# A cross-attention and mixture-of-experts kernel: loads, key/value bias and key preparation of its front arranged anew

## The chip, the cores and the metric

One core of one Trainium2 chip runs the whole program. The metric is the device time in microseconds from launch to end, the median of several executions. The profile's own times count from the start of its span.

## What is computed

The input is `x` of 2048 tokens by 256 (8 x 256 tokens) and a context of 512 keys by 256. Layer 0 is cross-attention and a routed feed-forward, each behind a layer norm and with a residual:

```python
q = (x @ Wq + bq).reshape(1, B * N, H, hd)          # H = 16 heads of 16
kv = (cond @ Wkv + bkv).reshape(1, -1, 2, H, hd)    # all 512 keys for all tokens
q = _fq_sym(q * scale, axis=-1)                     # int8 steps per token and head
k = _fq_sym(k, axis=-1)                             # per key and head
v = _fq_sym(v, axis=2)                              # per column over all keys
attn = _fq_unsigned(softmax(q @ k^T), axis=-1)      # 255 levels
out = (attn @ v) @ Wp + bp
x = x + out
# feed-forward: 8 experts, one per token by the router's argmax
g, u = bitlinear(xf, wg[e]), bitlinear(xf, wu[e])
y = bitlinear(square(relu(g)) * u, wd[e])           # bitlinear: weights ternary by mean |w|, inputs int8 per token
```

The weights of an expert become -1, 0 or 1 after a division by the mean of their absolute values. So each of the 24 expert matrices (8 experts, 3 matrices of 256 x 256) needs an absolute sum before it can be rounded.

## The kernel before

The program is written by hand for each engine: five blocks (SP, ACT, POOL, DVE, PE), each a fixed order of instructions that wait on semaphores. There is no planner; the order in a block is the order on the engine, and an instruction that waits holds up all that stand behind it.

The 2048 tokens are 16 tiles of 128. The main loop (`tile_work`, once for each engine) goes tile by tile in 8 units, one for each pair of heads; counted through from tile 0 they are numbered here as pairs 0, 1, 2 and so on. A pair needs scores on PE (L1339), the maximum on DVE (L893), a bias on POOL (L686, L690), the exponentials on ACT (L558), a transpose by DMA (SP, L418) and the product with the values on PE (L1357). Beside it, a tile's later stages (projection, routing, gate/up, down) run one to four tiles behind.

In front of the loop stands the front, which the change is about:

- SP loads, in this order, the biases broadcast to 65 rows (L394), `x_ln` of tile 0, `wkv_sb` whole, `x_ln` of tile 1, `wp_raw`, the router, `x_res` of two tiles, and after `ln1` of tile 0 `x_ln` of tile 2 (L395 to L403). ACT issues `ctxT` and `wq_sb` and, behind a wait for `ctxT` and `wkv_sb` (L486), the eight expert loads of 768 KB (L488).
- Biases enter a product as three bfloat16 parts (a rounded value, the rounded rest, the rest of that) on rows 0, 32 and 64 of `bias3`, multiplied by `ones_b` (`add_bias`, L1293). DVE splits the key/value part (L831 to L843), ACT and POOL the part of the query and the output projection (L572 to L582, L704, L708).
- PE makes the keys (L1300, into `scores[0]`), transposes the first layer norm (L1306), makes the values and the queries, then transposes the keys (L1388) and queries.
- DVE makes the layer norm statistics of tiles 0 and 1 (`first_stats`, `first_aggregate`), then for each half of the keys: `key_max`, `key_step`, `key_inverse`, `key_rounded`, `key_value`, and three bfloat16 parts with two rests between them (`key_part_0` to `key_part_2`, L926 to L970). The two halves are interleaved with the query's steps. Then come the values (L1002 to L1015) and the first two maxima.
- ACT copies the transposed norm out, does its bias parts and, between them, 15 absolute sums (`weights_abs`, L491, experts 0 to 4). It copies the four blocks of keys (L586) and the queries out. Then the first exponentials start.
- POOL fills `probs` (L647), completes `ident`, clears and fills small tiles, and makes the reciprocal roots (`first_rstd`, L658, L660).

DVE does the other nine absolute sums (L1029): two ahead of tile 0, the rest in its first five units. At pair 5 PE adds up all sums (L1533), and from pair 6 on POOL scales two matrices in each pair, DVE and ACT round one each one pair later (`W_FROM`, `W_EACH`). The first gate/up product (tile 0, at pair 19) waits for all 24.

Of the kernel before, what the change touches and what calls it, by code (L numbers as in the profile page):

```python
# [19 lines left out]
def cross_attention_moe(nc, x, ctx_t, wq, wkv, wp, biases, router, w_experts, out):  # L20
# [23 lines left out]
    ABS_COUNTS = (2, 2, 2, 1, 1, 1)  # L44
    WP_AT = 6
    W_FROM, W_EACH = 6, 2
# [10 lines left out]
    with ctx:  # L57
# [18 lines left out]
        bias_row = sb("bias_row", [BIAS_ROWS, 4 * D], fp32)  # L76
        bias_r1 = sb("bias_r1", [BIAS_ROWS, 4 * D], fp32)
        bias_hi = sb("bias_hi", [BIAS_ROWS, 4 * D], bf16)
        bias_mid = sb("bias_mid", [BIAS_ROWS, 4 * D], bf16)
        bias3 = sb("bias3", [P, 4 * D], bf16)  # L80
# [117 lines left out]
        got_kv = sem("got_kv")  # L198
# [6 lines left out]
        q_rep_set = sem("q_rep_set")  # L205
        idents_ready = sem("idents_ready")
        ones_ready = sem("ones_ready")
        kv_bias_cleared = sem("kv_bias_cleared")
        qp_bias_cleared = sem("qp_bias_cleared")
        qp_bias_rest = sem("qp_bias_rest")  # L210
        kv_bias_chain = sem("kv_bias_chain")
        kv_bias_ready = sem("kv_bias_ready")
# [90 lines left out]
        KV, QP = slice(0, 2 * D), slice(2 * D, 4 * D)  # L303
# [83 lines left out]
        def _(sp):  # L387
# [14 lines left out]
            after(sp, ln1_done, (None, 0))  # L402
            load(x_ln, x_ln_in, (None, 2))  # L403
# [63 lines left out]
        def raw(n):  # L467

            return w_raw[:, :, n // 3, n % 3, :]

        def made(n):

            m, e = n % 3, n // 3
            return gu_w[:, :, e, m, :] if m < 2 else dn_w[:, :, e, :]
# [4 lines left out]

        @block.scalar  # L480
        def _(act):
            act.dma_start(ctxT[:, :, :], ctx_t.rearrange("(c p) k -> p c k", p=P)).then_inc(got_kv, 16)
# [3 lines left out]
            act.wait_ge(got_kv, 32)  # L486
            for e in range(EXPERTS):
# [3 lines left out]
            def weights_abs(e):  # L491

                act.wait_ge(got_experts[e], 16)
                for m in range(3):
                    if 3 * e + m:
                        act.wait_ge(w_abs_ready, 3 * e + m)
# [87 lines left out]
            for k in range(KC):  # L584
                act.wait_ge(kT_psum, k + 1)
                nc.scalar.activation(kT[:, :, k * P:(k + 1) * P], key_banks[k], ACT.Copy).then_inc(kT_ready, 1)  # L586
                if k == 1:
                    weights_abs(3)
# [1017 lines left out]
```

## Time and profile before

| | |
|---|---|
| Median of 3 runs | 378.49 us (376.79 to 380.61) |
| The profiled execution | 377.72 us |
| Its span | 375.9 us |
| Busy share of the span: PE, DVE, ACT, POOL | 85%, 84%, 78%, 45% |
| First exponential (end of the front) | 34.65 us |
| HBM read, written | 12.33 MB, 2.10 MB |

The span is what the profiler saw of the program; 1.8 us of the time lie around it. Busy shares are means over the whole span; the front must be read from its own rows. In the page's 40 slices of 9.4 us, ACT stands at 1 and 3 tenths in the first two and at 9 in the next, DVE at 4 and 7, then 9.

How the views are read: the timeline lists instructions by start, with their length and, in brackets, the idle time of the engine before them and what ended it. "x8" means eight instructions merged into one row. SPq and ACTq are the issue of a DMA. The chain of waits lists what the end hung on, piece by piece, in order of time.

### The profile page before, as it was taken

To read this page: it belongs to the slowest core of one execution; us is meant where nothing else is said; L and a number is where in the kernel's file an instruction comes from. 1 tells how busy PE (TensorE), PEld (TensorE's weight loads), DVE (VectorE), ACT (ScalarE), POOL (GpSimd) and SP (SyncE) were. 2 spreads that over 40 slices of the span, in tenths; PEclk is the share of its full clock that TensorE was granted. 3 is DMA by queue.
4 is the path that set the end of the run, shared out by engine and by line. 5 is a ranking of instruction groups with operands and counts; after the bars stand their busy time and mean duration, and the time that the engine had idled before them with its cause. 6 is when DMAs were issued, how large, how long until landed. Compare 5 with 4: busy or idle time off the path is not lost.

```text
span 375.9 us, 8981 instructions
## 1 busy us (share of the span) xinstructions
PE 318.6 (85%) x2482; PEld 178.8 (48%) x2482; DVE 316.6 (84%) x705; ACT 293.3 (78%) x710; POOL 168.5 (45%) x506
## 2 busy tenths in 40 slices
PE   0955699799999998989899999999998999995964
PEld 0642244354445454545445554555554545554632
DVE  4797988998978999999999899989999999984641
ACT  1399699989878888989888889897989899983220
POOL 6220448873433535354535353535354545342322
PEclk9975555659688999999999899989999999896998
DMA  7991667657776687887866757675777687863000
GB/s 244 340 352 31 111 130 114 135 114 121 138 109 120 124 138 145 146 140 154 142 133 128 150 119 149 132 152 114 143 150 148 136 134 127 165 129 70 23 21 28
DMA packets 155746, 50.72 MB, mean 135 GB/s; under 512 B 146429, under 2 KB 153085, under 8 KB 155710
## 3 DMA queue, kind: packets, MB, share of 16 engines
q1 hardware_dynamic: 152990, 43.22, 60.3%
q10 hardware_dynamic: 2720, 7.08, 5.2%
q8 instruction: 15, 0.25, 0.3%
q14 instruction: 21, 0.17, 0.1%
HBM read 12.33 MB, written 2.10 MB: 38 GB/s over the span
## 4 chain that ended last, share of the span: by engine, by line
PE 25%; ACT 20%; DVE 16%; issue 15%; DMA 9%; POOL 5%; SPq 5%; ACTq 2%; DVEq 1%; POOLq 0%
ACT probs L558 14%; DVE s_max L893 10%; DMA probsT<-probs 7%; PE scores L1339 6%; SPq L418 3%; PE heads_out L1357 3%; POOL nb L686 3%; PE ffn L1462 2%; PE back L1429 2%; ACT w_scratch L497 2%; PE ffn L1417 2%; PE front L1313 2%; DMA wkv_sb<-in_wkv 2%; POOL nb L690 2%; ACTq L488 2%
## 5 line engine op out<-in xcount | busy, mean ns | idle before, releaser
L558 ACT ACTIVATE probs<-scores,nb,q_scale 128x512 uint8<-128x512 f32 x256 | 196.9, 778 | 36.6 <-POOL nb L690 35.9
L893 DVE TENSOR_REDUCE s_max<-scores 128x2 f32<-128x1024 f32 x128 | 155.4, 1215 | 22.6 <-PE scores L1339 21.9
L1339 PE MATMUL scores<-kT,qT 48*128 48x512 bf16 x256 | 88.1, 433 | 21.1 <-ACT probs L558 16.3
L686 POOL TENSOR_TENSOR nb<-s_max,q_nscale 128x2 f32<-128x2 f32 x128 | 32.9, 257 | 144.6 <-DVE s_max L893 127.1
L1339 PEld LDWEIGHTS scores<-kT,qT 48*128 48x128 bf16 x256 | 21.0, 94 | 80.0 <-ACT probs L558 55.7
L1417 PE MATMUL ffn<-gu_w,am 128*128 128x512 bf16 x224 | 58.1, 383 | 0.0
L1357 PEld LDWEIGHTS heads_out<-V,probsT 128*128 128x128 f16 x1024 | 37.5, 98 | 35.4 <-issue 23.1
L558 ACT ACTIVATION_READ_ACCUMULATOR probs<-scores,nb,q_scale 128x1 f32 x256 | 51.3, 200 | 0.0
L1357 PE MATMUL heads_out<-V,probsT 128*128 128x16 f16 x1024 | 46.3, 172 | 5.0 <-DMA probsT<-probs 4.9
L1462 PE MATMUL ffn<-dn_w,hm 128*128 128x256 bf16 x256 | 40.3, 299 | 2.7 <-DVE hm L1137 2.7
L690 POOL TENSOR_TENSOR nb<-nb,ln_levels 128x2 f32<-128x2 f32 x128 | 36.2, 283 | 10.0
L1462 PEld LDWEIGHTS ffn<-dn_w,hm 128*128 128x128 bf16 x256 | 24.8, 106 | 13.4 <-issue 6.5
L1417 PEld LDWEIGHTS ffn<-gu_w,am 128*128 128x128 bf16 x224 | 19.4, 99 | 19.3 <-issue 4.3
L1137 DVE TENSOR_TENSOR hm<-maskT,hT 128x1024 bf16<-128x1024 bf16 x32 | 21.6, 682 | 5.0 <-issue 2.9
L1137 DVE TENSOR_TENSOR am<-maskT,aT 128x1024 bf16<-128x1024 bf16 x32 | 21.8, 682 | 3.8 <-ACT maskT L502 3.8
L1313 PE MATMUL front<-wq_sb,lnT 128*128 128x256 f32 x64 | 24.4, 476 | 0.0
L1429 PE MATMUL back<-wp_sb,attnT 128*128 128x256 f32 x64 | 19.7, 437 | 0.0
L667 POOL TENSOR_SCALAR h_q<-h,h_mul 128x256 int16<-128x256 f32 x16 | 12.7, 795 | 13.8 <-DVE h_mul L1166 12.9
L660 POOL TENSOR_TENSOR rstd<-var,minus_half 128x1 f32<-128x1 f32 x32 | 17.6, 551 | 2.5
L502 ACT ACTIVATE qT<-front 128x1024 bf16<-128x1024 bf16 x16 | 16.3, 1018 | 0.7 <-PE front L1323 0.7
L502 ACT ACTIVATE lnT<-front 128x256 f32<-128x256 f32 x16 | 6.3, 393 | 12.1 <-issue 12.1
L502 ACT ACTIVATE maskT<-back 128x1024 bf16<-128x1024 bf16 x14 | 14.4, 1027 | 0.6 <-PE back L1446 0.2
(164 smaller groups left out, 491.6 us busy)
## 6 DMA issues: line engine op xcount, KB each, us to landing
w_raw<-in_w_experts ACTq DMA_DIRECT2D x8, 768.0 KB, 10.4
x_ln<-in_x SPq DMA_DIRECT2D x16, 128.0 KB, 2.3
x_res<-in_x SPq DMA_DIRECT2D x16, 128.0 KB, 2.7
probsT<-probs SPq DMA_TRANSPOSE x128, 3.1
out_x<-y SPq DMA_DIRECT2D x16, 128.0 KB, 1.9
ctxT<-in_ctx_t ACTq DMA_DIRECT2D x1, 512.0 KB, 5.6
wkv_sb<-in_wkv SPq DMA_DIRECT2D x1, 512.0 KB, 7.1
bias_row<-in_biases SPq DMA_DIRECT2D x1, 260.0 KB
```

The lines of the kernel that those rows point to most:

```text
L502: nc.scalar.activation(to, bank, func).then_inc(done.sem, 1)
L558: nc.scalar.activation(low[:, j, :, 0], scores[i][:, j, :], ACT.Exp, bias=nb[:, i, j:j + 1], scale=q_scale[:, parity(t), hd:hd + 1], accum ...
L686: nc.gpsimd.tensor_tensor(nb0[:, i, :], s_max[:, i, :], q_nscale[:, parity(t), 2 * pair:2 * pair + 2], ALU.mult) \
L690: nc.gpsimd.tensor_tensor(nb[:, i, :], nb0[:, i, :], ln_levels[:, :], ALU.add) \
L893: nc.vector.tensor_reduce(s_max[:, pair % 2, :], scores[pair % 2][:, :, :], axis=AX.X, op=ALU.max) \
L1137: nc.vector.tensor_tensor(to[:, c, :, :], maskT[:, tile_slot(t, 4), :, :], src[:, c, :].unsqueeze(1).broadcast_to([P, EXPERTS, P]), ALU.mu ...
L1313: ins = nc.tensor.matmul(front[:, 0:D], lnT1[:, c, :], wq_sb[:, c, :], start=False, stop=(c == DC - 1))
L1339: last = nc.tensor.matmul(scores[pair % 2][:, j, :], qT[r, parity(t), pair, :], kT[r, pair, :], start=True, stop=True)
L1357: last = nc.tensor.matmul(heads_out[:, hd * HD:(hd + 1) * HD], probsT[:, pair % RING, j * KC + k, :], V[:, k, hd * HD:(hd + 1) * HD], star ...
L1417: last = nc.tensor.matmul(gate_bank(t), am[:, c, e, :], gu_w[:, c, e, :, :].rearrange("p a n -> p (a n)"), start=(i == 0), stop=(i == DC * ...
L1429: nc.tensor.matmul(back[:, 0:D], attnT[:, c, :], wp_sb[:, c, :], start=False, stop=False)
L1462: last = nc.tensor.matmul(ffn[:, 0:D], hm[:, c, e, :], dn_w[:, c, e, :], start=(i == 0), stop=(i == DC * EXPERTS - 1))
```

## The change

Loads (SP and ACT). `wkv_sb` is loaded in two halves, the keys' and the values', each with its own semaphore. The biases of key and value are one row (`bias_kv`, 2 KB); the rest is broadcast to 65 rows as before. SP now loads experts 0, 2 and 4, ACT the other five, without the wait for `wkv_sb`. `x_ln` of tile 1 stands behind expert 0.

```diff
-            sp.dma_start(bias_row[:, :], biases.broadcast_to([BIAS_ROWS, 4 * D])).then_inc(got_bias, 16)
             load(x_ln, x_ln_in, (None, 0))
-            sp.dma_start(wkv_sb[:, :, :], wkv.rearrange("(c p) n -> p c n", p=P)).then_inc(got_kv, 16)
+            load_wkv(K_HALF, got_k)
+            sp.dma_start(bias_row[:, :], biases[:, QP].broadcast_to([BIAS_ROWS, 2 * D])).then_inc(got_bias, 16)
+            sp.dma_start(bias_kv[:, :], biases[:, 0:2 * D]).then_inc(got_kv_bias, 16)
+            load_wkv(V_HALF, got_v)
+            load_experts(0)
             load(x_ln, x_ln_in, (None, 1))
+            load_experts(2)
+            after(sp, ln1_done, (None, 0))
+            load(x_ln, x_ln_in, (None, 2))
+            load_experts(4)
             sp.dma_start(wp_raw[:, :, :], wp.rearrange("(c p) n -> p c n", p=P)).then_inc(got_wp, 16)
...
-            act.wait_ge(got_kv, 32)
-            for e in range(EXPERTS):
+            for e in (1, 3, 5, 6, 7):
                 act.dma_start(w_raw[:, :, e, :, :], ...
```

PE. It first runs 11 products of a tile of ones with itself. The bias of keys and values is a float32 product of one row of ones with `bias_kv`, added behind the others. Queries now come before values, and the transposes of the queries between those of the two key halves.

```diff
+            pe.wait_ge(ones_b_ready, 1)
+            for i in range(WARM_UP):
+                nc.tensor.matmul(ffn[:, :], ones_b[:, 0:P], ones_b[:, :], start=True, stop=True)
             pe.wait_ge(ones_ready, 1)
-            pe.wait_ge(kv_bias_ready, 3)
-            pe.wait_ge(got_kv, 32)
+            pe.wait_ge(got_k, 32)
+            pe.wait_ge(got_kv_bias, 16)
             for k in range(KC):
-                add_bias(k_psum_v[:, k, :], 0)
                 product(k_psum_v[:, k, :], ...
-                        biased=True).then_inc(k_psum, 1)
+                        more=True)
+                nc.tensor.matmul(k_psum_v[:, k, :], ones[0:1, :], bias_kv[0:1, 0:D], start=False, stop=True) \
+                    .then_inc(k_psum, 1)
```

ACT. Its order in the front becomes: bias part 0, layer norm copy, two bias parts, one absolute sum, then key parts with single sums between them, key and query copies, and seven sums at the end. Five more sums go into the first five units of tile 0.

```diff
+            act.wait_ge(qp_bias_cleared, 1)
+            bias_part(0, 1, bias_hi)
+            first_norm_out((None, 0))
+            bias_part(32, 3, bias_mid)
+            bias_part(64, 4, bias_row)
+            weights_abs(0)
+            key_part(0, 0)
+            weights_abs(1)
+            key_part(1, 0)
+            key_part(0, 1)
+            key_part(2, 0)
+            weights_abs(2)
+            key_part(1, 1)
+            keys_out(0)
+            keys_out(1)
+            key_part(2, 1)
             queries_out((None, 0))
-            for e in range(4, ABS_SPLIT):
-                weights_abs(e)
+            keys_out(2)
+            keys_out(3)
+            for n in range(3, ABS_IN_FRONT):
+                weights_abs(n)
             act.wait_ge(probs_set, RING // 2)
             exps((None, 0), 0)
...
                     exps(t, u + 1)
+                    if number(t) == 0 and ABS_IN_FRONT + u < 3 * ABS_SPLIT:
+                        weights_abs(ABS_IN_FRONT + u)
```

POOL. The two fills of `probs` move from its start to behind `first_rstd` of tile 1; its two bias subtractions and some clearing go to DVE or away.

DVE. The key/value splitting goes. DVE clears and fills the small tiles at its start and splits the query and projection bias around the first norm (two casts, two subtractions; before, these were ACT's and POOL's). Statistics of tile 1 still stand ahead of `key_max(0)`. The three `key_part` casts of each half are gone to ACT:

```diff
             key_max(0)
             key_step(0)
             key_inverse(0)
             key_rounded(0)
+            key_value(0)
             key_max(1)
             key_step(1)
-            key_value(0)
             key_inverse(1)
-            key_part_0(0)
+            key_rest_0(0)
             key_rounded(1)
-            key_rest_0(0)
-            key_part_1(0)
             key_value(1)
             key_rest_1(0)
-            key_part_0(1)
-            key_part_2(0)
+            query_steps((None, 0))
             key_rest_0(1)
-            query_steps((None, 0))
-            key_part_1(1)
             query_inverse((None, 0))
+            query_scaled((None, 0))
             key_rest_1(1)
-            query_scaled((None, 0))
-            key_part_2(1)
             query_rounded((None, 0))
```

DVE's nine absolute sums all go into tile 0: two in its first unit, one in each of the others.

Weights. `W_FROM` goes from 6 to 9: the sums are added up at pair 8 and rounding begins at pair 9. Gates and ups of all experts are rounded first, then the downs; the first gate/up product waits for the first 16 matrices, the first down product for all.

## Rows read from the trace of the kernel before

**Rows 1.** Chain of waits to the first exponential: start us, length us, what.
```profile
1.68 7.10 DMA wkv_sb<-in_wkv
...
27.77 0.73 ACT w_scratch L497 x2
...
30.06 1.01 ACT kT L586
...
34.65 1.54 ACT probs L558 x3
```

**Rows 2.** Timeline, ACT's and DVE's queue: start, length, engine, line, what, forms.
```profile
8.81 6.44 ACTq L488 DMA_DIRECT2D w_raw<-in_w_experts  x8
...
15.57 0.62 ACT L572 ACTIVATE bias_hi<-bias_row 65x512 bf16<-65x512 f32 x1
...
35.05 1.27 DVE L1029 TENSOR_REDUCE w_abs<-w_raw 128x1 f32<-128x512 f32 x2
```

**Rows 3.** Windows, tiles 0 to 2: stretch, length, busy us by engine, clock, DMA.
```profile
34.60:53.20 18.60, 14.28 (x78) 5.98 (x79) 17.38 (x33) 14.16 (x35) 6.09 (x23) 0.50 0.55 106
53.20:72.50 19.30, 16.81 (x107) 7.77 (x105) 16.25 (x32) 18.37 (x45) 16.24 (x39) 0.59 0.68 118
72.50:92.30 19.80, 19.29 (x135) 10.59 (x134) 17.45 (x35) 17.63 (x42) 12.02 (x33) 0.67 0.60 117
```

The busy columns stand in the order PE, PEld, DVE, ACT, POOL; the last three are granted clock, DMA share and GB/s.

**Rows 4.** Windows of 2 us in the front, same columns.
```profile
2.00:4.00 2.00, 0.00 (x0) 0.00 (x0) 0.00 (x0) 1.22 (x2) 2.00 (x2) 1.00 0.67 196
4.00:6.00 2.00, 0.00 (x0) 0.00 (x0) 0.77 (x1) 0.00 (x0) 1.97 (x5) 1.00 1.03 352
6.00:8.00 2.00, 0.00 (x0) 0.00 (x0) 1.93 (x4) 0.00 (x0) 0.47 (x2) 1.00 1.06 383
8.00:10.00 2.00, 0.29 (x2) 0.32 (x3) 1.87 (x5) 0.00 (x0) 0.00 (x0) 1.00 1.18 270
...
16.00:18.00 2.00, 2.00 (x7) 0.93 (x6) 1.85 (x4) 1.94 (x5) 1.15 (x1) 1.00 1.04 405
```

**Rows 5.** Two loads: issue in the timeline, then KB and us from issue to landing.
```profile
1.22 0.49 ACTq L483 DMA_DIRECT2D wq_sb<-in_wq  x1
...
2.65 0.74 SPq L398 DMA_DIRECT2D wp_raw<-in_wp  x1
...
wq_sb<-in_wq ACTq DMA_DIRECT2D x1, 256.0 KB, 6.4
wp_raw<-in_wp SPq DMA_DIRECT2D x1, 256.0 KB, 7.2
```

**Rows 6.** Timeline, PE, key products and the bias products ahead of them.
```profile
9.88 1.92 PE L1300 MATMUL scores<-wkv_sb,ctxT 128*128 128x256 f32 x4
...
13.94 0.30 PE L1295 MATMUL scores<-bias,ones_b 128*128 128x256 bf16 x1
14.07 1.03 PE L1300 MATMUL scores<-wkv_sb,ctxT 128*128 128x256 f32 x4
...
14.94 0.27 PE L1295 MATMUL scores<-bias,ones_b 128*128 128x256 bf16 x1
```

**Rows 7.** Timeline, DVE: norm statistics of tile 0 and the start of the key chain.
```profile
9.64 0.43 DVE L847 BATCH_NORM_STATS2 bn<-x_ln 128x6 f32<-128x256 f32 x1
...
10.38 0.17 DVE L898 MEMSET ones<- 128x128 f32 x1
...
13.75 0.69 DVE L926 TENSOR_REDUCE k_max<-scores 128x32 f32<-128x512 f32 x1 [1.29 <-PE scores L1300]
...
14.48 0.18 DVE L931 TENSOR_SCALAR k_step<-k_max 128x32 f32<-128x32 f32 x1
...
15.08 0.69 DVE L940 TENSOR_TENSOR k_i<-scores,k_inv 128x512 int16<-128x512 f32 x1
```

**Rows 8.** Timeline, DVE's casts of the bias beside POOL's fills.
```profile
0.73 3.55 POOL L647 MEMSET probs<- 128x2048 f16 x2 [0.29 <-POOLq L1596]
...
5.23 1.52 DVE L831 CAST bias_hi<-bias_row 65x512 bf16<-65x512 f32 x1 [3.88 <-DMA bias_row<-in_biases]
5.27 0.95 POOL L653 MEMSET k_rep<- 128x1024 bf16 x1
...
7.70 0.42 DVE L837 CAST bias_mid<-bias_r 65x512 bf16<-65x512 f32 x1
```

More of the change, by code:

```diff
@@ L584, in _, with bias_part, key_part @@
-            for k in range(KC):
+            def bias_part(row, ready, source):
+                act.wait_ge(qp_bias_chain, ready)
+                nc.scalar.activation(bias3[row:row + 1, :], source[row:row + 1, :], ACT.Copy).then_inc(qp_bias_ready, 1)
+            def key_part(j, i):
+                act.wait_ge(k_chain[i], 5 + 2 * j)
+                ins = nc.scalar.activation(part(j, i), heads_of((k_q, k_r1, k_s)[j], i), ACT.Copy)
+                ins.then_inc(k_rep_ready if j == PARTS - 1 else k_chain[i], 1)
@@ L645, in _ @@
         def _(pool):
-            for i in range(RING // 2):
-                nc.gpsimd.memset(probs[:, 2 * i:2 * i + 2, :, :], OFFSET).then_inc(probs_set, 1)
             pool.wait_ge(zero_ready, 1)
@@ L1173, in tile_work @@
                     maxima(t, u + 2)
[L1174 to L1177 removed]
+                    if number(t) == 0:
+                        weights_abs(3 * ABS_SPLIT + u)
+                        if u == 0:
+                            weights_abs(3 * EXPERTS - 1)
                     if u == 0:
@@ L1295, in add_bias, with product @@
                 nc.tensor.matmul(to, ones_b[:, 0:P], bias3[:, which * D:(which + 1) * D], start=True, stop=False)
-            def product(to, lhs, rhs, biased=False):
+            def product(to, lhs, rhs, more=False):
                 for c in range(DC):
-                    last = nc.tensor.matmul(to, lhs(c), rhs(c), start=(c == 0 and not biased), stop=(c == DC - 1))
+                    last = nc.tensor.matmul(to, lhs(c), rhs(c), start=(c == 0), stop=(c == DC - 1 and not more))
                 return last
@@ L1373, in _ @@
                     turn_norm((None, 0), front, ln1, ln1_done, lnT1_psum)
-            for c in range(DC):
-                nc.tensor.matmul(scores[1][:, c, :], bias3[:, D + c * P:D + (c + 1) * P], ones_b[:, :],
-                                 start=True, stop=False)
-                product(scores[1][:, c, :], lambda i: wkv_sb[:, i, D + c * P:D + (c + 1) * P],
-                        lambda i: ctxT[:, i, :], biased=True).then_inc(v_psum, 1)
             pe.wait_ge(got_wq, 16)
@@ L1382, in _, with turn_keys @@
                 queries((None, 0), c)
-            for k in range(KC):
+            pe.wait_ge(got_v, 16)
+            for c in range(DC):
+                product(scores[1][:, c, :], lambda i: wkv_sb[:, i, D + c * P:D + (c + 1) * P],
+                        lambda i: ctxT[:, i, :], more=True)
+                nc.tensor.matmul(scores[1][:, c, :], bias_kv[0:1, D + c * P:D + (c + 1) * P],
+                                 ones[0:1, :].unsqueeze(1).broadcast_to([1, KC, P]), start=False, stop=True) \
+                    .then_inc(v_psum, 1)
+            def turn_keys(k):
                 pe.wait_ge(k_rep_ready, k // 2 + 1)
+                if k == 0:
+                    pe.wait_ge(k_rep_set, 1)
                 if k == 3:
@@ L1528, in tile_work @@
                             queries(ahead2, 0)
[L1529 removed]
+                    if t[0] is None and 8 * t[1] + u == W_FROM - 1:
                         pe.wait_ge(w_abs_ready, 3 * ABS_SPLIT)
```

196 lines of the change are left out of this document (83 added, 113 removed).

## Prediction

> **What bounds the kernel now.** I read the chain of waits first, over the time up to the first exponential. It begins with the load of `wkv_sb`, passes to ACT at 8.79 us, and from there nearly every piece to the first exponential at 34.65 us is ACT's or waits for ACT [rows 1]. The timeline says why: ACT issues the eight expert loads from 8.81 to 15.25 us, and only then copies `lnT1` out and begins the query bias and the 15 absolute sums [rows 2]. So the front costs 34.65 us, and ACT is its bound. The windows by tile come next: tiles 0, 1 and 2 last 18.6, 19.3 and 19.8 us. In tile 0 DVE is busy 17.38 us and ACT 14.16; in tile 1 ACT is busy 18.37 of 19.30; in tile 2 PE 19.29 of 19.80 [rows 3]. Nothing behind tile 2 is touched, so the change can act in three ways: it moves the first exponential, lengthens tile 0, or shifts the weight work by three pairs.
>
> **When the inputs land.** Four terms settle this, all in the KB of the page (1.024 kB).
>
> Rate: by 8 us (196 + 352 + 383) x 2 = 1862 kB have moved; with the expert loads under way it is 405 GB/s [rows 4]. I use 402.
>
> Lag: `wp_raw`, issued at 2.65 us, lands 7.2 us later, at 9.85 [rows 5]. By then ACT's 768 KB and SP's 1284 KB have moved, 2101 kB, which the windows reach at 8 + 239/270 = 8.9 us. So a load is reported 1.0 us behind its last bytes.
>
> Share of the queues: `wq_sb` lands at 1.22 + 6.4 = 7.6 us [rows 5], so its bytes were through at 6.6, when 1096 + 0.6 x 383 = 1330 kB had moved. 786 kB of it was ACT's; SP had 0.41.
>
> Place in the queue: the new order puts 128 (`x_ln` 0) + 256 (keys' half) + 130 + 2 (biases) + 256 (values' half) + 768 (expert 0) ahead of `x_ln` 1, 1668 KB with its own 128. ACT's queue is never empty meanwhile: its five expert loads no longer wait for `wkv_sb`, and ACT has issued them by about 8 us (from 3.2 us, at 6.44/8 = 0.8 each) [rows 2]. SP issues `x_ln` 2 and expert 4 behind `ln1` of tile 0, near 8.5 us, while experts 0 and 2 are still in its queue, so no engine runs dry. By the same sums all loads, `wp`, router and `x_res` at the end, are in by 26 us, and the first of those is wanted in pair 6 of tile 0.
>
> At a share of 0.41 for the first 772 KB and one half for the rest, 3675 KB = 3763 kB move first: 8 + 1901/402 + 1.0 = 13.7 us. Shared evenly throughout it is 12.9. The same sums put the key/value bias, the last input of the key product, at 7.5 us.
>
> **PE.** The key products ran at two speeds: four pieces in 1.92 us at 9.88, just after PE's first work, and in 1.03 at 14.07 [rows 6]. The granted clock reads 1.00 (the 2.4 GHz level) in both stretches [rows 4], so here the durations tell: PE had been idle until 9.7 us and busy since. Eleven products on the constant fill the wait from 1.2 us. The float32 bias product is not in this trace; between 0.27 (the bf16 one it replaces) and 0.51 us (half of four float32 pieces) I take 0.51, since type and width are the same. Two key chunks then end at 7.5 + 2 x 1.54 = 10.6 us at the fast level, 13.3 at the slow one. Both are before 14.4, when DVE can look at them.
>
> **DVE.** `first_stats` and `first_aggregate` of tile 1 stand ahead of `key_max(0)` in DVE's program. Today `x_ln` 1 is early and they cost nothing; in the new order all of the key chain is queued behind this wait. With L the landing of `x_ln` 1, `key_max(0)` starts at L + 0.74 (9.64 to 10.38), ends its rounding 2.02 us later (13.75 to 15.77) and its value, an operation of the same size, 0.7 us after that [rows 7]: L + 3.45.
>
> **ACT from there.** The six key parts move to ACT: DVE's copies took 0.42 us; ACT's price is taken from its cast of 512 columns, 0.62 us [rows 2], with the handover 0.65. In order after L + 3.45: six parts 3.9, nine sums at 0.73 = 6.6 (the tenth waits on expert 0 and is done before), four `kT` copies at 0.97 = 3.9, `qT` 1.0 [rows 1]: 15.4 us. Waits add 2.4: part 1 of half 0 for its rest, which stands behind `key_step(1)` and the inverse (1.45), part 0 of half 1 for `key_value(1)` (0.7), the last two `kT` copies for PE (0.25). The first exponential is at L + 21.2 = 34.9 us. Of these, seven sums (5.1 us) stand behind the last `kT` copy; scores, maximum and bias need 2.5 us there and are hidden, so the sums end last. The bias splitting that DVE loses (4.4 us, 5.23 to 9.64) [rows 7, 8] is worth nothing by itself, since DVE now waits for `x_ln` 1 in that time.
>
> **POOL.** The two fills of `probs` (3.55 us) move from the start to just behind `first_rstd` of tile 1, L + 1.65 to L + 5.2, over the key chain. The trace shows what that can do: a cast on DVE took 1.52 us under a fill on POOL, the like one 0.42 without [rows 8]. (The Trainium skill, SBUF — State Buffer, section "SBUF: two separate sides", states an exclusive lock on a port pair shared by VectorE and GpSimd; the trace agrees, by that 1.52 against 0.42.) `key_step(0)` is due at L + 1.5, `key_step(1)` at L + 4.1. The second held to the end of the fills is within the 21.2; without any hold it would be 20.2. The first held through one fill adds 1.0, through both 2.6. I take 1.0: the row nearest is a DVE operation that arrives at a running fill. First exponential 35.9 us: +1.3.
>
> **Tile 0 and after.** DVE's first two sums (1.27 us) lay in a wait at 35.05 [rows 2] and now lie within the tile, which DVE fills: +1.3. Five of ACT's sums (3.65 us) come in too; ACT has 18.6 - 14.16 = 4.4 us free, so I take 0 for them; if that cover is gone they cost up to 3.65. The weight work, three pairs later, moves three ACT pieces of 0.62 from tile 1 to tile 2: tile 1 is ACT's (up to -1.9), tile 2 then has ACT at 19.5 of 19.8 (0 to +1.9): together 0. The gates and ups come first now and are done by pair 17, before the first gate product at pair 19. The changed bias product in the loop is the same instruction. SP's `V` transposes come at about 30 us, behind loads in by 26, so nothing.
>
> Sum: +1.3 + 1.3 = +2.6 us on the profiled execution's 377.72 us (span 375.9): **380.3 us**. That execution lies 0.8 us below the median of the runs; the same step on the median gives 381.1.
>
> **Rivals.** (a) *The front gets shorter.* If SP's queue had over half of the rate, `x_ln` 1 could land by 9.9 us (SP moving all alone would have it at 8.6), and the key product at 10.6 would decide. `key_max(0)` at 10.7 gives a first exponential at 31.2 (L + 21.2 less 0.74) or 32.2 with the hold and, without or with the 1.3 of tile 0, 374.3 to 376.6 us; 371.9 if ACT's waits of 2.4 us go too. For it: the loads do start 5 us earlier and ACT is free by 8 us. Against it: 0.41 in the one place where the trace lets the share be read. It decides from L below about 10.5.
>
> (b) *`x_ln` 1 is later still.* ACT's expert rows are 3 KB, SP's first rows 1 KB. If the engines took one load from each queue in turn, ACT would move 3840 KB before `x_ln` 1 is through: 5640 kB, 8 + 9.4 + 1.0 = 18.4 us, a first exponential 4.7 us later, 385.0 us. Row for row it would be 15.0 us, 381.6. For it: the larger transfer took the larger share before 6.6 us. (The Trainium skill, DMA: Bandwidth & Descriptors, section "Queues, rings and completion order", says that each engine switches between queues packet by packet, a packet being several descriptors. By that rule it is (b); no row here shows packets in turn.)
>
> (c) *POOL and ACT take what I called covered.* Both fills ahead of `key_step(0)` add 1.6, the ACT sums in tile 0 up to 3.65: 381.9 to 385.
>
> (d) *The constant does not do what it is there for.* PE idles from 6 to 7.5 us and may be slow again: two chunks end at 13.3, all four at 19.8 instead of 14.4. The second half of the keys is then 2.7 us late: 383.0 us.
>
> **Chances.** Forecast, within 378 to 382.3: 0.49. (a) 0.18, of which 0.13 is below 374.7. (b) 0.18, (c) 0.10, (d) 0.05. About 1%, 3.8 us on 378.5, is what a measurement of this kernel can tell from no change. Faster: 0.13. Slower: the part above 382.3 us of (b), (c) and (d) together, 0.29. Same: 0.58, the forecast, (a)'s upper end and the low ends of (b) and (c). The range reaches from (a)'s middle to (b)'s end: 374.5 to 385.3. What is most unknown in it is L.
>
> **What would show it.** Right: DVE idle until about 13.7 us on `bn` of tile 1, with the key products done by then; `k_max` at 14 to 15; a `k_step` of over 1 us under POOL's fills; seven sums in a row ahead of the first exponential, at 35 to 37 us; tile 0 at 19.5 to 20. Wrong: a `k_max` released by PE before 12 us makes it (a); `bn` of tile 1 after 16 us makes it (b); key pieces of 1.9 us make it (d). If the first exponential is right and the time is not, the error lies in tiles 0 to 2.

## The result and the profile after

The changed kernel takes 384.22 us (median of 4 runs, 383.24 to 385.37) beside 379.1 us for the kernel before in the same comparison. The ratio is 1.014, with a 95% interval of 1.0089 to 1.0191. The time is 3.9 us above the forecast of 380.3 (3.1 above the 381.1 that the same step gave on the median) and inside its range. The likeliest case was a change within 1%; the middle of the interval is slower by over 1%. Ratios, here and below, leave out executions over 1.5% above the fastest of their kernel.

The profiled execution took 383.33 us (span 381.5). Two marks cut the span: ACT's first exponential, and POOL's fourth `q_nscale` (that of tile 3, late in tile 2). Both are in every kernel's timeline. In the kernel before, the third and the fourth `q_nscale` are these:

```profile
63.85 0.32 POOL L698 TENSOR_TENSOR q_nscale<-q_step,head_scale 128x16 f32<-128x16 f32 x1
83.66 0.27 POOL L698 TENSOR_TENSOR q_nscale<-q_step,head_scale 128x16 f32<-128x16 f32 x1
```

| stretch, us | before | after | difference |
|---|---|---|---|
| start to first exponential | 34.65 | 37.56 | +2.9 |
| first exponential to the mark | 49.01 | 50.72 | +1.7 |
| mark to the end of the span | 292.24 | 293.22 | +1.0 |
| span | 375.9 | 381.5 | +5.6 |

**The front.** The chain of waits of the changed kernel up to 40 us (start, length, what) answers [rows 1]:

```profile
3.47 12.82 DMA x_ln<-in_x
16.31 0.44 DVE bn L877
...
20.33 1.68 DVE k_step L949
...
31.15 1.02 ACT kT L615
...
36.12 0.73 ACT w_scratch L530 x2
```

The load of `wkv_sb` and ACT's issue of the expert loads are gone from it. In their place stands one load of 128 KB, `x_ln` of tile 1, under way for 12.82 us. What is queued behind it on DVE shows in DVE's and POOL's timeline (start, length, engine, line, what; in brackets the idle time before and what ended it), the answer to [rows 7, 8]:

```profile
16.31 0.43 DVE L877 BATCH_NORM_STATS2 bn<-x_ln 128x6 f32<-128x256 f32 x1 [6.78 <-DMA x_ln<-in_x]
...
16.98 0.66 DVE L944 TENSOR_REDUCE k_max<-scores 128x32 f32<-128x512 f32 x1
17.68 0.18 DVE L949 TENSOR_SCALAR k_step<-k_max 128x32 f32<-128x32 f32 x1
17.92 3.54 POOL L748 MEMSET probs<- 128x2048 f16 x2
...
20.33 1.67 DVE L949 TENSOR_SCALAR k_step<-k_max 128x32 f32<-128x32 f32 x1
21.40 0.56 POOL L750 MEMSET y<- 128x256 f32 x2
```

DVE stands idle for 6.78 us in front of a statistic of 0.43 us, and `key_max(0)` starts as soon as that is through. PE had the two key chunks ready long before, as its timeline says, the answer to [rows 6]:

```profile
1.46 4.88 PE L1360 MATMUL ffn<-ones_b 128*128 128x512 bf16 x11 [1.46 <-DVE ones_b L860]
7.45 1.10 PE L1294 MATMUL scores<-wkv_sb,ctxT 128*128 128x256 f32 x4 [1.12 <-DMA bias_kv<-in_biases]
8.48 0.69 PE L1367 MATMUL scores<-bias_kv,ones 1*128 1x256 f32 x2
9.11 1.13 PE L1294 MATMUL scores<-wkv_sb,ctxT 128*128 128x256 f32 x4
10.17 0.69 PE L1367 MATMUL scores<-bias_kv,ones 1*128 1x256 f32 x2
```

The keys' products run at the fast level, 1.10 us for a chunk, and two chunks are done at 10.86 us. So PE waits for DVE, DVE for the load, and ACT for both. ACT then ends the front with seven sums in a row, as its timeline and a row of POOL's say:

```profile
31.15 1.02 ACT L615 ACTIVATE kT<-back 128x1024 bf16<-128x1024 bf16 x1
32.05 0.63 ACT L530 ACTIVATE w_scratch<-w_raw 128x512 bf16<-128x512 f32 x1
...
34.65 0.19 POOL L734 TENSOR_TENSOR nb<-nb,ln_levels 128x2 f32<-128x2 f32 x1
...
37.56 0.76 ACT L591 ACTIVATE probs<-scores,nb,q_scale 128x512 uint8<-128x512 f32 x1
```

The bias of the first exponential is ready at 34.84 us, 2.7 us ahead of its use, so it is the sums that end last.

**What the loads did.** Windows of 2 us in the front (stretch, length, busy us of PE, PEld, DVE, ACT, POOL; granted clock, DMA share, GB/s), the answer to [rows 4]:

```profile
2.00:4.00 2.00, 2.00 (x7) 0.62 (x6) 1.49 (x14) 1.24 (x2) 1.42 (x4) 1.00 1.03 322
4.00:6.00 2.00, 2.00 (x6) 0.60 (x4) 0.00 (x0) 0.00 (x0) 0.56 (x1) 1.00 1.09 320
6.00:8.00 2.00, 0.88 (x4) 0.53 (x4) 0.96 (x2) 0.47 (x1) 0.00 (x0) 1.00 0.95 336
8.00:10.00 2.00, 2.00 (x9) 1.12 (x7) 1.50 (x4) 0.16 (x1) 0.00 (x0) 1.00 1.03 396
```

The first window (0 to 2 us) shows 29 GB/s, the three that follow these 378, 395 and 405. Summed to 15.3 us, one lag of 1.0 us ahead of the landing, 4880 kB or some 4770 KB have moved. SP's loads up to and with `x_ln` 1 are 1668 KB of it: a share of 0.35.

**Tiles 0 to 2.** Windows between the first exponentials of tiles 0, 1, 2 and 3, the answer to [rows 3]:

```profile
37.56:56.18 18.62, 14.15 (x76) 5.45 (x77) 15.02 (x24) 17.08 (x47) 5.63 (x20) 0.50 0.54 105
56.18:75.92 19.74, 17.43 (x110) 8.46 (x110) 17.14 (x38) 17.23 (x42) 12.37 (x33) 0.59 0.72 117
75.92:97.57 21.65, 20.10 (x144) 10.91 (x143) 19.12 (x41) 19.86 (x49) 16.55 (x41) 0.70 0.60 118
```

Tile 0 is as long as before, with DVE 2.4 us less busy and ACT 2.9 us more. Tile 2 lasts 21.65 us where the stretch of [rows 3] has 19.8, and PE, DVE and ACT are each busy for 19 to 20 us of it.

### The profile page after: what moved, and what is told of

Read it like the earlier page. It is cut to its first block, busy times and chain, and to the rows that moved or that the text cites. A ratio compares the mean times of both kernels' runs of the same rounds, so it can differ in the third digit from the quotient of the medians.

```text
span 381.5 us, 9017 instructions
## 1 busy us (share of the span) xinstructions
PE 330.2 (87%) x2499; PEld 182.2 (48%) x2499; DVE 313.5 (82%) x697; ACT 295.2 (77%) x714; POOL 165.0 (43%) x502
## 4 chain that ended last, share of the span: by engine, by line
PE 26%; ACT 21%; DVE 20%; issue 18%; POOL 6%; DMA 5%; SPq 1%; DVEq 1%; POOLq 0%; ACTq 0%
ACT probs L591 14%; DVE s_max L923 10%; PE scores L1333 6%; DMA x_ln<-in_x 3%; PE front L1307 3%; PE ffn L1474 3%; POOL nb L734 2%; DMA probsT<-probs 2%; PE heads_out L1351 2%; POOL nb L730 2%; PE back L1438 2%; PE ffn L1426 2%; PE back L1455 2%; ACT w_scratch L530 2%; PE back L1294 2%
## 5 line engine op out<-in xcount | busy, mean ns | idle before, releaser
L591 ACT ACTIVATE probs<-scores,nb,q_scale 128x512 uint8<-128x512 f32 x256 | 196.8, 779 | 36.1 <-POOL nb L734 35.5
L730 POOL TENSOR_TENSOR nb<-s_max,q_nscale 128x2 f32<-128x2 f32 x128 | 32.1, 251 | 150.9 <-DVE s_max L923 132.1
L1333 PEld LDWEIGHTS scores<-kT,qT 48*128 48x128 bf16 x256 | 21.2, 95 | 82.0 <-ACT probs L591 55.6
L1474 PE MATMUL ffn<-dn_w,hm 128*128 128x256 bf16 x256 | 41.8, 307 | 2.7 <-DVE hm L1131 2.7
L1307 PE MATMUL front<-wq_sb,lnT 128*128 128x256 f32 x64 | 26.0, 503 | 0.0
L535 ACT ACTIVATE qT<-front 128x1024 bf16<-128x1024 bf16 x16 | 16.3, 1018 | 0.1
L702 POOL TENSOR_TENSOR var<-mv,eps 128x1 f32<-128x1 f32 x32 | 6.4, 200 | 19.7 <-DVE mv L882 13.3
## 6 DMA issues: line engine op xcount, KB each, us to landing
w_raw<-in_w_experts ACTq DMA_DIRECT2D x5, 768.0 KB, 13.7
```

Source lines behind the costliest of these rows:

```text
L535: nc.scalar.activation(to, bank, func).then_inc(done.sem, 1)
L591: nc.scalar.activation(low[:, j, :, 0], scores[i][:, j, :], ACT.Exp, bias=nb[:, i, j:j + 1], scale=q_scale[:, parity(t), hd:hd + 1], accum ...
L730: nc.gpsimd.tensor_tensor(nb0[:, i, :], s_max[:, i, :], q_nscale[:, parity(t), 2 * pair:2 * pair + 2], ALU.mult) \
L1307: ins = nc.tensor.matmul(front[:, 0:D], lnT1[:, c, :], wq_sb[:, c, :], start=False, stop=(c == DC - 1))
L1333: last = nc.tensor.matmul(scores[pair % 2][:, j, :], qT[r, parity(t), pair, :], kT[r, pair, :], start=True, stop=True)
L1474: last = nc.tensor.matmul(ffn[:, 0:D], hm[:, c, e, :], dn_w[:, c, e, :], start=(i == 0), stop=(i == DC * EXPERTS - 1))
```

## Experiments

The table has what each kernel's trace shows: when `bn` of tile 1 starts (the landing of `x_ln` 1, called L, unless DVE was busy), the duration of the first two key chunks' products on PE, the first exponential, the stretch from there to the mark, and the ratio of times.

| kernel | `bn` 1 | key chunks | first exp. | to the mark | ratio (95%) |
|---|---|---|---|---|---|
| before | 11.71 | 1.92, 1.92 | 34.65 | 49.01 | 1 |
| changed | 16.31 | 1.10, 1.13 | 37.56 | 50.72 | 1.014 (1.009 to 1.019) |
| e7_experts_wait | 10.16 | 1.10, 1.13 | 31.79 | 50.73 | none |
| e1_norm_input_early | 12.70 | 2.05, 2.08 | 43.01 | 50.36 | 1.030 (1.021 to 1.040) |
| e14_early_and_constant | 11.76 | 1.10, 1.13 | 34.72 | 50.72 | 1.011 (1.005 to 1.017) |
| e8_experts_on_sp | 10.66 | 1.10, 2.08 | 39.15 | 50.74 | 1.024 (1.018 to 1.030) |
| e11_longer_constant | 10.51 | 1.10, 1.13 | 32.52 | 50.70 | 1.003 (0.999 to 1.007) |
| e9_no_constant | 16.27 | 2.05, 2.08 | 41.01 | 50.29 | 1.025 (1.020 to 1.031) |
| e3_fills_first | 16.07 | 1.10, 1.82 | 38.93 | 50.69 | 1.011 (1.003 to 1.020) |
| e6_seven_sums | 16.37 | 1.10, 1.13 | 35.18 | 50.74 | 1.008 (1.003 to 1.013) |
| e2_weights_from_6 | 16.23 | 2.05, 2.08 | 40.11 | 49.70 | 1.012 (1.002 to 1.022) |
| e10_combined | 10.60 | 1.10, 1.13 | 29.94 | 50.70 | 0.997 (0.993 to 1.001) |
| e12_weights_early | 10.45 | 1.03, 1.13 | 33.41 | 49.68 | 1.002 (0.999 to 1.005) |
| e13_weights_mid | 10.38 | 1.03, 1.13 | 31.68 | 50.80 | 0.999 (0.995 to 1.003) |

**Is it the sharing of the queues?** e7 adds one line to the changed kernel: ACT issues its five expert loads only when the keys' inputs are in.

```diff
             nc.scalar.activation(first_exp[:, :], eps[:, :], ACT.Exp)
+            act.wait_ge(got_k, 32)
             for e in (1, 3, 5, 6, 7):
```

> The changed kernel with one line given back: ACT issues its five expert loads only when the keys' inputs have landed. The order on SP is untouched, x_ln of tile 1 still behind expert 0. Theory (the early expert loads on the other queue are what makes x_ln 1 late, not its place alone): with ACT's queue empty from 6 to 9 us, SP's 1668 KB are through at about 9.2 us and x_ln 1 lands at 10.2 instead of 16.3; the second key maximum, PE's by then, comes at 14.5 instead of 19.6 and the first exponential at 31 to 33 us; time 378 to 380. Rival (place alone: 1668 KB cannot be through sooner): x_ln 1 lands after 14 us and the time stays above 382.

Its DVE and ACT timelines:

```profile
10.16 0.43 DVE L878 BATCH_NORM_STATS2 bn<-x_ln 128x6 f32<-128x256 f32 x1 [0.53 <-DMA x_ln<-in_x]
10.83 0.66 DVE L945 TENSOR_REDUCE k_max<-scores 128x32 f32<-128x512 f32 x1
...
14.56 1.29 DVE L950 TENSOR_SCALAR k_step<-k_max 128x32 f32<-128x32 f32 x1
...
31.79 0.76 ACT L592 ACTIVATE probs<-scores,nb,q_scale 128x512 uint8<-128x512 f32 x1
```

SP's order is untouched, and `x_ln` 1 lands 6.15 us earlier because ACT's queue holds nothing but its first two loads for a while. The first exponential follows by 5.77 us. So the late landing, and with it the front's loss, comes from ACT's expert loads beside SP's queue. With L this early another bound comes up: e7's chain of waits starts with the load of `bias_kv` and then runs through PE, keys, queries and values, to the first key transposes at 20.61 us, and only then to ACT. The time itself is not decided by this kernel: its four runs lie between 375.89 and 389.44 us (377.92 in the profiled one).

**The load moved in SP's own queue.** e1 puts `x_ln` 1 right behind `x_ln` 0.

```diff
             load(x_ln, x_ln_in, (None, 0))
+            load(x_ln, x_ln_in, (None, 1))
             load_wkv(K_HALF, got_k)
...
-            load(x_ln, x_ln_in, (None, 1))
```

> The changed kernel with one load moved: x_ln of tile 1 is issued second on SP instead of seventh. Theory (the front waits for this load, which landed at 16.3 us): the first key maximum is released by PE at about 11 us instead of starting at 16.98. Next in line is then expert 0, whose first absolute sum at 14.8 us stands ahead of the first key part on ACT: that part starts at about 15.9 instead of 19.73. First exponential at 32.5 instead of 37.56, time about 379 us. Rival (ACT's own order, ten sums and six parts, is the bound whatever DVE does): the first exponential stays above 36 us and the time above 382.

It became 3% slower than before, where about the time of before had been expected: a miss. Its PE and DVE timelines:

```profile
1.46 3.85 PE L1360 MATMUL ffn<-ones_b 128*128 128x512 bf16 x11 [1.46 <-DVE ones_b L860]
9.16 2.05 PE L1294 MATMUL scores<-wkv_sb,ctxT 128*128 128x256 f32 x4 [3.86 <-DMA wkv_sb<-in_wkv]
11.14 1.22 PE L1367 MATMUL scores<-bias_kv,ones 1*128 1x256 f32 x2
...
16.27 2.11 DVE L949 TENSOR_SCALAR k_step<-k_max 128x32 f32<-128x32 f32 x1
```

The norm's input is early, but 128 KB ahead of them made the next loads late (the keys' weights are there at 9.16, where the changed kernel has all inputs of its keys at 7.45; `bias_row` at 10.25 and 7.01). PE, idle for 3.86 us after the constant, ran its keys at 2.05 us a chunk. The values' products, which the change put ahead of the key transposes, then ended at 31.8 us (21.2 in the changed kernel), and the transposes and all of ACT's copies waited for them. e14 is e1 with one number changed, 24 products of the constant instead of 11:

```diff
-    WARM_UP = 11
+    WARM_UP = 24
```

> e1_norm_input_early with one number changed: 24 products of the constant instead of 11, so that TensorE is busy until the key weights land (9.16 in e1, after 3.9 us without work). If e1 lost its time to TensorE's slower level alone: key pieces at 1.03 to 1.13 instead of 2.05 and 1.22, values done near 23.5, first exponential 33 to 34 (43.01 in e1, 37.56 in the changed kernel, 31.79 in e7_experts_wait whose keys begin 2 us earlier), time near 380. If the later key weights and the moved load cost it in themselves: first exponential above 37.5 and the time no better than the changed kernel's 384.

```profile
1.46 8.30 PE L1360 MATMUL ffn<-ones_b 128*128 128x512 bf16 x24 [1.46 <-DVE ones_b L860]
9.67 1.10 PE L1294 MATMUL scores<-wkv_sb,ctxT 128*128 128x256 f32 x4
...
13.84 3.09 DVE L949 TENSOR_SCALAR k_step<-k_max 128x32 f32<-128x32 f32 x1
...
13.35 3.54 POOL L748 MEMSET probs<- 128x2048 f16 x2
```

PE is at the fast level throughout, the first exponential comes 8.3 us earlier than in e1, and the ratio falls from 1.030 to 1.011. What is left of e1's loss is its keys, 2.2 us later than the changed kernel's, and a `key_step(0)` of 3.09 us behind both fills. The time was expected near 380 and is 381.98.

**All expert loads behind the early inputs.** e8 gives all eight to SP's queue, with `x_ln` 1 second in it; ACT issues `ctxT` and `wq` alone.

```diff
             load(x_ln, x_ln_in, (None, 0))
+            load(x_ln, x_ln_in, (None, 1))
...
-            load_experts(0)
-            load(x_ln, x_ln_in, (None, 1))
-            load_experts(2)
+            for e in range(4):
+                load_experts(e)
             after(sp, ln1_done, (None, 0))
             load(x_ln, x_ln_in, (None, 2))
-            load_experts(4)
+            for e in range(4, EXPERTS):
+                load_experts(e)
...
-            for e in (1, 3, 5, 6, 7):
-                act.dma_start(...)
```

> The changed kernel with all eight expert loads on SP behind the values' weights, and x_ln of tile 1 second; ACT's queue carries the context and wq only. Theory: nothing competes with the early inputs; keys' weights land by 6 us, the biases by 6.5, x_ln 1 by 4, expert 0 at 10.3. PE starts the keys at 6.5 and DVE the first maximum at 10. With PE at 2.4 GHz in the front the first exponential is at 30 to 32 us and the time 377 to 379; with PE at 1.2 GHz there (as in two of the last runs) the keys end at 19 us and the first exponential is at 36, time 383. Rival (ten sums and the key parts on ACT are the bound): first exponential at 36 or later whatever the clock.

The first exponential came at 39.15 us, later than either branch. PE's timeline, and its windows (columns as above):

```profile
7.79 1.10 PE L1291 MATMUL scores<-wkv_sb,ctxT 128*128 128x256 f32 x4 [1.81 <-DMA bias_kv<-in_biases]
8.82 1.18 PE L1364 MATMUL scores<-bias_kv,ones 1*128 1x256 f32 x2
9.93 2.08 PE L1291 MATMUL scores<-wkv_sb,ctxT 128*128 128x256 f32 x4
```

```profile
6.00:8.00 2.00, 0.21 (x1) 0.24 (x2) 0.00 (x0) 0.00 (x0) 0.00 (x0) 1.00 1.02 289
8.00:10.00 2.00, 2.00 (x7) 0.96 (x6) 1.76 (x4) 0.63 (x1) 0.00 (x0) 0.72 1.04 408
10.00:12.00 2.00, 2.00 (x5) 1.17 (x5) 1.22 (x4) 0.00 (x0) 0.44 (x2) 0.50 1.03 399
```

The granted clock falls from the 2.4 GHz level (1.00) to that of 1.2 GHz (0.50) after PE sat idle for 1.81 us and had begun the keys, and the same products double. e11 changes only `WARM_UP`, from 11 to 20:

> e8_experts_on_sp with one number changed: 20 products of the constant instead of 11, so that TensorE has no idle time between the constant and the key products (1.81 us of it in e8, whose key pieces fell from 1.10 to 2.05 us after the first). If e8 lost its time to TensorE's slower level in the front: key pieces stay at 1.03 to 1.10, the fp32 bias product at 0.69, the first exponential stands near 32.3 (29.94 of e10_combined, which has seven sums in the front, plus three sums of 0.78), and the time is near 379. If e8 lost it to the expert loads behind SP's queue: first exponential near 39 again and 387 us. If it was the fills' hold of the key step alone: between, about 37.

```profile
1.45 6.25 PE L1357 MATMUL ffn<-ones_b 128*128 128x512 bf16 x20 [1.45 <-DVE ones_b L857]
7.56 1.10 PE L1291 MATMUL scores<-wkv_sb,ctxT 128*128 128x256 f32 x4
8.59 0.69 PE L1364 MATMUL scores<-bias_kv,ones 1*128 1x256 f32 x2
9.22 1.13 PE L1291 MATMUL scores<-wkv_sb,ctxT 128*128 128x256 f32 x4
```

First exponential 32.52 us (32.3 expected) and 378.73 us (379 expected). Nine products of a constant make the front 6.6 us shorter and the median 8.8; in the two profiled executions the other 2.4 us lie behind the mark and are not shown to come from the constant. So e8's loss in the front was PE's clock, and with it the hold of `key_step(0)` (2.43 us in e8, 0.18 in e11); the expert loads behind SP's queue cost nothing that shows.

**The constant by itself.** e9 takes the eleven products out of the changed kernel.

```diff
             pe.wait_ge(ones_b_ready, 1)
-            for i in range(WARM_UP):
-                nc.tensor.matmul(ffn[:, :], ones_b[:, 0:P], ones_b[:, :], start=True, stop=True)
```

> The changed kernel without the eleven products on the constant. Theory (PE's clock in the front counts through the value products, which now stand ahead of the key transposes): key pieces take 2.0 us instead of 1.1, the values end at 28 to 29 us instead of 21.2, the key transposes wait for them, and the first exponential is at 39 to 40.5 us instead of 37.56; time 1.5 to 3 us more. Rival (the wait for x_ln 1 hides PE): first exponential within 0.6 us of 37.56 and the time unchanged.

```profile
7.33 2.05 PE L1294 MATMUL scores<-wkv_sb,ctxT 128*128 128x256 f32 x4 [7.33 <-DMA bias_kv<-in_biases]
9.30 1.22 PE L1365 MATMUL scores<-bias_kv,ones 1*128 1x256 f32 x2
```

The norm's input lands as in the changed kernel (16.27), the keys run at half speed, the values end at 29.8 and the first exponential is 3.45 us later (41.01, a little beyond what was expected; the median of 387.66 is 3.4 more, where 1.5 to 3 had been expected). The constant is therefore worth 3.45 us of the front in the changed kernel, by the route of the values and the key transposes.

**The fills.** e3 puts the two fills of `probs` back at the start of POOL's program.

> The changed kernel with POOL's two fills of probs back at POOL's start. Theory (the fills hold key_step(1) up, 1.67 us against 0.18): key_step(1) takes 0.2 us, the rest of the key chain and the first exponential come 1.4 us earlier, 36.1 us; time 1.4 less, 382.8. Rival (the hold is hidden by ACT's own work behind it): first exponential within 0.4 us of 37.56.

`key_step(1)` took 0.18 us instead of 1.67, as expected. The time does not tell: PE fell to the slow level in the middle of the second chunk (1.82 us at 9.17, after 1.26 us of idle time), the values came late, and the first exponential was at 38.93, not 36.1. The hold is shown; its price of 1.5 us on the path is not shown by this kernel alone.

**The sums.** e6 sets `ABS_IN_FRONT = 7` instead of 10.

> The changed kernel with seven instead of ten of ACT's absolute sums ahead of the first exponential; tile 0 takes eight, one in each pair, instead of five. Theory (the sums behind the last kT copy end last in the front, at 0.81 us each): first exponential 2.4 us earlier, 35.1 us, since the first bias is ready at 34.84; tile 0 longer by 0 to 1 us (ACT is busy 17.1 of its 18.6 us); time 1.5 to 2.4 less, 382.3. Rival (what leaves the front comes back in tile 0): tile 0 longer by 2.4 us and the time unchanged.

First exponential 35.18, as expected. The stretch to the mark is 50.74, as with ten, so three more sums of ACT within tile 0 cost nothing there. Seen together: the sums do end the front, and up to the mark moving them into the tile was free. In the time it is not shown: the ratio is 1.008 and the changed kernel's 1.014, with intervals that overlap, and the last stretch of the profiled execution is 3.4 us longer than the changed kernel's.

**The weights.** e2 puts `W_FROM` back to 6 and VectorE's sums back at the pairs of before (2, 2, 2, 1, 1, 1).

```diff
-    W_FROM, W_EACH = 9, 2
+    W_FROM, W_EACH = 6, 2
+    ABS_COUNTS = (2, 2, 2, 1, 1, 1)
```

> The changed kernel with the weight rounding begun at pair 6 again, and DVE's nine absolute sums in the places of the kernel before (two ahead of tile 0, then 2, 2, 1, 1, 1). Theory (the shift by three pairs costs in tile 2, where ACT is full): first exponential unchanged at 37.5 us, tiles 1 and 2 together 1.2 us shorter (40.2 instead of 41.4), time 1.2 us less, 383. Rival (the growth behind the front is chance, PE's clock falling in more tiles): tiles 1 and 2 keep their 41.4 us.

Its front was slow on PE (2.05 us a chunk from 7.02), so its time says little, but the stretch to the mark is 49.70 us beside 50.72. POOL's `q_nscale` of tiles 2 and 3, in the changed kernel and then in e2:

```profile
66.57 0.31 POOL L742 TENSOR_TENSOR q_nscale<-q_step,head_scale 128x16 f32<-128x16 f32 x1
88.28 0.31 POOL L742 TENSOR_TENSOR q_nscale<-q_step,head_scale 128x16 f32<-128x16 f32 x1
```

```profile
70.02 0.32 POOL L743 TENSOR_TENSOR q_nscale<-q_step,head_scale 128x16 f32<-128x16 f32 x1
89.81 0.27 POOL L743 TENSOR_TENSOR q_nscale<-q_step,head_scale 128x16 f32<-128x16 f32 x1
```

The step that is mostly tile 2 takes 21.71 us with the weights three pairs later and 19.79 without, as in the kernel before (19.81). The changed kernel wins a little of it back earlier, 0.3 us in the step of tile 1 and 0.6 in tile 0. e12 repeats the stretch with a fast front: 49.68, beside 50.70 of e11.

**Toward a better kernel.** e10 joins e8, e3's fills, e6's seven sums and a constant of 14; e12 joins e8, the fills, a constant of 20 and e2's places; e13 is e12 with eight sums in the front and the weights from pair 8.

> All that the runs point to: experts on SP behind the early inputs, x_ln 1 second, POOL's fills first, seven sums in the front and eight in tile 0, fourteen products on the constant so that PE is busy until the inputs are there. Theory: first maximum at 10 to 11 us, no held step, first exponential at 28 to 29 us if PE keeps 2.4 GHz; tile 0 at 19.0, weights from pair 9 (+1): 28.5 against 34.65 before, less 1.5 given back: 374 us, 1.2% under the kernel before. Rival (front time saved comes back behind it): the first exponential is below 31 us and the time still 378 or more.

> The front of e10_combined (experts on SP, norm's second tile early, fills at GpSimd's start, a constant of 20) with ten sums in the front and the weights' work and VectorE's sums at the pairs of before. First exponential near 32.3, that is 2.35 before the one of before. If the later weights are what e10_combined paid in tiles 0 to 2 (its 4.7 us shrank to 3.0 by tile 3's mark): the stretch from the first exponential to tile 3's mark takes 49.0 to 49.7 as in before and e2 and the lead of 2 us is kept to tile 3, time about 375.5 to 376. If it is something else (sums left in tile 0, the clock): 50.7 as in after, time 377 or more.

> As e12_weights_early, with eight sums in the front instead of ten and the weights from pair 8 instead of 6. First exponential near 30.7. By the shift's price of 1.0 to 1.6 us for three pairs, two pairs cost about 0.9: the lead of 4 us is 2.5 to 3 at tile 3's mark, time about 375. If ScalarE's sums and the weights in the tiles cost more than in the front, it is no better than e12.

e10 has its first exponential at 29.94 us, 4.7 earlier than the kernel before, 3.0 of that are left at the mark, and the median is 376.9 (374 expected), a ratio of 0.997 with 1 inside the interval. e13 keeps 1.2 us at the mark, with a ratio of 0.9987. e12 met its expectation up to the mark (49.68 against 49.0 to 49.7, lead 0.6 us, as its constant held the keys back to 8.53 us) and ended at 378.27, not at 376. Two pairs cost e13 as much as three cost the changed kernel (50.80), not the 0.9 that had been scaled; but e13 also has more of ACT's sums in tile 0 and VectorE's in other places, so the price of the pairs alone is not shown. None beats the kernel before by more than its measurement tells. A gain in the front is worth less than its size at the end, and the next paragraph says what is known of that.

**The last stretch.** From the mark to the end these kernels have the same work, but for the last of the down matrices: where the weights start at pair 9, POOL scales four of them behind the mark, as in this row of the changed kernel (mark at 88.28), and DVE and ACT round them.

```profile
89.66 1.36 POOL L798 TENSOR_SCALAR dn_w<-w_raw,w_inv 128x512 int16<-128x512 f32 x2
```

In the profiled executions the stretch took 292.24 us before and between 291.6 (e13) and 296.6 us (e6) in the others, mostly 292 to 295. The late matrices do not set it: e9 and e3, which have them too, took 292.2 and 292.3, and e12, which has none of them there, 294.7. The windows of two later tiles of the changed kernel show one source:

```profile
128.19:147.69 19.50, 18.21 (x152) 10.25 (x151) 17.75 (x40) 16.68 (x41) 8.90 (x31) 0.91 0.70 129
147.69:166.32 18.63, 17.43 (x153) 9.62 (x152) 17.66 (x40) 16.67 (x41) 8.92 (x30) 1.00 0.70 141
```

The work is the same to a tenth of a microsecond on DVE, ACT and POOL; the tile at a granted clock of 0.91 takes 0.87 us more than the one at 1.00. Which tiles fall differs between executions. So the +1.0 us of this stretch is within what executions of any of these kernels show, and whether a part of it belongs to the change is open: one profiled execution of the kernel before can't tell.

## Why the prediction was right, and where it was not

The mechanism was the right one: DVE holds the key chain behind the second tile's norm input, which lands behind the expert loads, and the front ends with ACT's sums. That the time was missed by so little is in part luck. The range reached from 374.5 to 385.3 us, from faster to slower; the likeliest part of it, 378 to 382.3, was missed; and by the prediction's own sign, `bn` of tile 1 after 16 us, rival (b) came true (16.31). Two terms came out higher than forecast, L and the weights, and two that were forecast did not come, a hold of 1.0 us and a growth of tile 0 of 1.3, and these partly offset them. Of the terms, one by one:

- *The landing, L.* Forecast 13.7 us, measured 16.3, so the front's largest error, +2.6. The failing step is the share of the queues: 0.41 read off `wq_sb` [rows 5] for the first 772 KB and one half after that. SP in fact got 0.35 over the whole of it. L lies between the rival's two readings, row for row (15.0) and load for load (18.4), so a later landing of the kind of rival (b) is what came. e7 shows the cause: with ACT's expert loads held back L is 10.16. Why the share was 0.35 is not shown. It was that already when `bias_kv` landed (516 of some 1460 KB), while most of what ACT had moved was `ctxT` and `wq`, as in the kernel before. What differs there is SP's own loads, whose rows are shorter now (2 KB of biases and 1 KB of `wkv_sb`, 4 and 2 before), and the expert loads behind ACT's two; no run varies the row size alone. (The Trainium skill, DMA: Bandwidth & Descriptors, section "Queues, rings and completion order", has each engine turn from queue to queue by whole packets. By that the larger rows take the larger share; the measured 0.35 agrees in direction, and no run here shows the packets themselves.)
- *From L to the first exponential.* Forecast 21.2 us, measured 21.25. Inside it two errors cancel almost: the seven sums took 5.51 us, not 5.1, since in this row they start 0.81 us apart where 0.73 had been taken [rows 1]; some waits were shorter. e6 (16.37 + 21.2 less three times 0.81 is 35.1; measured 35.18) repeats it.
- *The hold of `key_step(0)`.* Forecast 1.0 us, measured none. It ended at 17.86, and the first fill started at 17.92. By the prediction's own times that was a tie (due at L + 1.5 and 0.18 long, with the fill at L + 1.65), and it was counted as a hit. `key_step(1)` was held for 1.5 us, of which the 21.2 contained 1.0; POOL's fills of `y`, which follow, made up the rest. In e1, e8 and e14 the first one met the fills, with 2.11, 2.43 and 3.09 us instead of 0.18: holds of 1.9, 2.3 and 2.9 us. So the hold is real, and when the first one arrives decides whether it is met.
- *PE.* The key and value bias was forecast for 7.5 us and is there at 7.45, but two errors cancel in that: 2014 kB had moved by 8 us where 1862 were taken, and SP's share of them was smaller. Two chunks were to end at 10.6 and end at 10.86. The float32 bias product costs 0.69 us where 0.51 was taken, off the path.
- *Tile 0.* Forecast +1.3 for VectorE's sums, measured 0.0. The step misread a row: the two sums at 35.05 [rows 2] already lay behind the first exponential at 34.65 [rows 1], so all nine were in tile 0 before and none came in. DVE's busy time there even fell, from 17.38 to 15.02 us [rows 3], because one sum, the work on the weights' steps and the scaling of `wp` moved on into tile 1 and the rest of the second score maximum into the front. ACT's sums cost nothing further (e6), as put.
- *The weights three pairs later.* Forecast 0 with bounds of ±1.9: tile 1 was to win what tile 2 loses. Tile 2 took the whole +1.9 (21.71 against 19.79 of e2 between the `q_nscale` rows) and tile 1 gave back only 0.3 (19.77 against 20.07), tile 0 another 0.6. With e2 and e12 against the changed kernel the net price, with the places of VectorE's sums, is 1.0 us. Another 0.7 us (49.7 against 49.01) stays even there, all of it in the step of tile 1 (20.07 in e2, 19.35 before), and was not split: the experiments leave ACT's sums and the new order of gates and ups as candidates.
- *The constant.* Rival (d) was given 0.05 and 2.7 us. The constant worked in the one profiled execution of the changed kernel; whether it did in the other three is not known. But e1, e2, e3 and e8, which have the same eleven products, ran all or most of the keys at the slow level, so the risk was larger, and the price is 3.45 us (e9, without any), by a route that the prediction did not see: not the second half of the keys but the values' products, which stand ahead of the key transposes on PE.

Together: +2.6 for L, -1.0 for the hold, +0.4 up to the mark (1.7 for 1.3), +1.0 after it, which is the 3.0 us between 380.3 and the profiled 383.3.

That left three open points. Why 128 KB ahead of the key weights cost them and `bias_row` 1.7 to 3.2 us (e1; `bias_row` 2.3 in e14), where 128 KB at SP's share of 0.35 of 402 GB/s would be 0.9. Why PE's clock falls in some fronts and not in others: not by the idle time alone, since e2 was slow after 0.69 us without work and e6 fast after 0.70. And how much of the last stretch is the change's.

## What to carry to other kernels

When loads are put in a new order, price the landing of each by the bytes that *both* queues will have moved by then, and do not carry a share over from another mix of loads: 0.41 from the kernel before was too high here, and one half for the later loads too. Then look at which engine's program order puts a late input ahead of an early one: here a statistic of 0.43 us for the next tile held the key chain of this one for 6 us. If PE is kept running for its clock, the safe length reaches until the inputs arrive: with no gap, e11 to e14 all kept the fast level, while with gaps of 0.69 to 3.86 us some fronts lost it and some did not. Products beyond the arrival cost their own time (in e12 the keys began at 8.53 us, in e10 at 7.43); a gap can cost half the speed of the products that follow.

## What the runs showed of the hardware that was not expected

- A GpSimd fill can hold up a VectorE operation for many times the operation's own length. `key_step` of 128x32, 0.18 us alone, took 1.67 us (changed kernel, until both `y` fills were through at 21.96) and 3.09 us (e14, from 13.84 to 16.93, while the two `probs` fills ran from 13.35 to 16.89). (The Trainium skill, SBUF — State Buffer, section "SBUF: two separate sides", states a lock that is held for the whole instruction. The traces agree with the lock; but VectorE did not get in between two fills that follow each other, with the second due at about 15.1 us in e14.)
- A float32 product with one row of weights (1x256) costs 0.69 us at the fast level and 1.22 at the slow one, as against 0.27 to 0.30 for the bf16 product over 128 rows that it replaced [rows 6].
- The granted clock of the windows shows PE's slow front in e1, e3 and e8 (0.50), but reads 1.00 in the kernel before [rows 4, 6] and in e9 up to 12 us, while their chunks take 1.92 and 2.05 us. In the front the durations tell the level, and the column alone does not.
